# Normalizing the node rows in the edge stage, and summing row and attention on TensorE

## What was changed

LayerNorm and ReLU of the node rows move into the edge stage: in every second edge step one group of 512 rows of x is loaded, normed by VectorE and ScalarE, and stored to a new DRAM tensor `h_nodes`. The residual stage loads these rows in the place of x. GpSimd's addition is gone: TensorE multiplies the normed rows and the attention with the identity, one after the other into the same PSUM tile, where it had transposed their sum. The copy of the edge counts moves ahead of the reciprocal, and the lags of the residual stage's steps are shorter.

```diff
+        def nodes(eng, fn):
+
+            def at(s):
+                if s.index % 2 == 0:
+                    fn(Step(eng, s.index // 2, s.index // 4, s.index // 2 % 2, 0, s.index // 2 == NG, NODE_SIZES, 2))
+            return at
...
+                def load_nodes(s):
+                    if s.had(2):
+                        sp.wait_ge(hn_ready, s.ago(2))
+                    sp.dma_start(xn[0:s.rows, s.slot, 0:s.tiles, :], node_rows(x, s)).then_inc(xn_landed[s.slot], 16)
+
+                def store_nodes(s):
+                    sp.wait_ge(hn_ready, s.done)
+                    sp.dma_start(node_rows(k["h"], s), hn[0:s.rows, s.slot, 0:s.tiles, :])\
+                        .then_inc(hn_stored[s.slot], 16)
+
+                walk(sp, EU, 2, [(0, load_attr), (0, nodes(sp, load_nodes)), (6, nodes(sp, store_nodes))], EDGE_SIZES,
+                     unrolled=True)
+                wait_stored(sp, hn_stored)
...
+                def node_stats(s):
+                    dve.wait_ge(xn_landed[s.slot], s.landed())
+                    for j in range(s.tiles):
+                        last = dve.bn_stats(stat_n[0:s.rows, s.slot, j, :], xn[0:s.rows, s.slot, j, :])
+                    last.then_inc(stat_n_ready, 1)
+
+                def node_mean_var(s):
+                    dve.wait_ge(stat_n_ready, s.done)
+                    for j in range(s.tiles):
+                        last = dve.bn_aggr(mv_n[0:s.rows, s.slot, j, :], stat_n[0:s.rows, s.slot, j, :])
+                    last.then_inc(mv_n_ready, 1)
+
+                def node_shift(s):
+                    dve.wait_ge(rstd_n_ready, s.done)
+                    if s.had(2):
+                        dve.wait_ge(hn_ready, s.ago(2))
+                    dve.scalar_tensor_tensor(shift_n[0:s.rows, s.slot, :], mv_n[0:s.rows, s.slot, :, 0], -1.0,
+                                             rstd_n[0:s.rows, s.slot, :], ALU.mult, ALU.mult)\
+                        .then_inc(shift_n_ready, 1)
...
-                walk(dve, EU, 2, [(4, choose_second), (4, score_and_compare), (2, stats), (2, one_hots),
-                                  (3, choose_first), (4, messages), (2, mean_var)], EDGE_SIZES, unrolled=True)
+                walk(dve, EU, 2, [(4, choose_second), (4, score_and_compare), (4, nodes(dve, node_shift)), (2, stats),
+                                  (3, nodes(dve, node_stats)), (2, one_hots), (3, choose_first), (4, messages),
+                                  (3, nodes(dve, node_mean_var)), (2, mean_var)], EDGE_SIZES, unrolled=True)
...
+                def node_scale(s):
+                    act.wait_ge(mv_n_ready, s.done)
+                    act.activation(lnvar_n[0:s.rows, s.slot, :], mv_n[0:s.rows, s.slot, :, 1], ACT.Ln,
+                                   bias=k["eps"][0:s.rows, :]).then_inc(ln_n_ready, 1)
+                    act.wait_ge(ln_n_ready, s.done)
+                    act.activation(rstd_n[0:s.rows, s.slot, :], lnvar_n[0:s.rows, s.slot, :], ACT.Exp, scale=-0.5)\
+                        .then_inc(rstd_n_ready, 1)
+
+                def node_norm(s):
+                    act.wait_ge(shift_n_ready, s.done)
+                    if s.had(2):
+                        act.wait_ge(hn_stored[s.slot], s.landed_before())
+                    for j in range(s.tiles):
+                        last = act.activation(hn[0:s.rows, s.slot, j, :], xn[0:s.rows, s.slot, j, :], ACT.Relu,
+                                              bias=shift_n[0:s.rows, s.slot, j:j + 1],
+                                              scale=rstd_n[0:s.rows, s.slot, j:j + 1])
+                    last.then_inc(hn_ready, 1)
...
-                walk(act, EU, 2, [(0, norm), (2, group_sums), (0, evacuate), (1, weights), (0, queries), (1, places)],
+                walk(act, EU, 2, [(0, norm), (2, group_sums), (1, nodes(act, node_scale)), (0, evacuate), (1, weights),
+                                  (0, queries), (1, places), (2, nodes(act, node_norm))],
                      EDGE_SIZES, unrolled=True)
...
-                        sp.wait_ge(h_ready, free)
-                    sp.dma_start(xg[0:s.rows, s.slot, 0:s.tiles, :], node_rows(x, s))\
-                        .then_inc(x_landed[s.slot], 16)
+                        sp.wait_ge(turned, free)
+                    sp.dma_start(h[0:s.rows, s.slot, 0:s.tiles, :], node_rows(k["h"], s))\
+                        .then_inc(h_landed[s.slot], 16)
                     if s.had(R):
                         sp.wait_ge(attn_ready, free)
+                        sp.wait_ge(counts_ready, free)
                     sp.dma_start(acc[0:s.rows, s.slot, 0:s.tiles, :], node_rows(k["table"], s))\
                         .then_inc(acc_landed[s.slot], 16)
...
+                    if s.had(R):
+                        pool.wait_ge(turned, free)
                     pool.tensor_tensor(
                         attn[0:r, s.slot, 0:n, :].rearrange("p t (h d) -> p t h d", h=H),
                         acc[0:r, s.slot, 0:n, 0:D].rearrange("p t (h d) -> p t h d", h=H),
                         weight_inv[0:r, s.slot, 0:n, :].unsqueeze(3).broadcast_to([r, n, H, DH]), ALU.mult)\
                         .then_inc(attn_ready, 1)
-                    pool.wait_ge(h_ready, s.done)
-                    pool.wait_ge(attn_ready, s.done)
-                    if s.had(R):
-                        pool.wait_ge(turned, free)
-                    pool.tensor_tensor(h1[0:r, s.slot, 0:n, :], h[0:r, s.slot, 0:n, :],
-                                       attn[0:r, s.slot, 0:n, :], ALU.add).then_inc(h1_ready, 1)
...
-                def stats(s):
...
-                    dve.wait_ge(x_landed[s.slot], full)
-                    for j in range(n):
-                        last = dve.bn_stats(stat[0:r, s.slot, j, :], xg[0:r, s.slot, j, :])
-                    last.then_inc(stats_ready, 1)
+                    dve.tensor_copy(cols(k["in_deg"], s, 4), acc[0:r, s.slot, 0:n, CCOL]).then_inc(counts_ready, 1)
                     dve.wait_ge(weight_ready, s.done)
                     dve.reciprocal(weight_inv[0:r, s.slot, 0:n, :], weight[0:r, s.slot, 0:n, :])\
                         .then_inc(inv_ready, 1)
-                    dve.wait_ge(stats_ready, s.done)
-                    dve.sem_inc(held, 1)
-                    dve.tensor_copy(cols(k["in_deg"], s, 4), acc[0:r, s.slot, 0:n, CCOL])
-                    for j in range(n):
-                        last = dve.bn_aggr(mv[0:r, s.slot, j, :], stat[0:r, s.slot, j, :])
-                    last.then_inc(mv_ready, 1)
-
-                def norm_shift(s):
-                    r, n = s.rows, s.tiles
-                    dve.wait_ge(rstd_ready, s.done)
-                    dve.scalar_tensor_tensor(shift[0:r, s.slot, 0:n], mv[0:r, s.slot, 0:n, 0], -1.0,
-                                             rstd[0:r, s.slot, 0:n], ALU.mult, ALU.mult)\
-                        .then_inc(shift_ready, 1)
 
                 def measure(s):
                     dve.wait_ge(h1T_ready, s.done)
@@ -1200,31 +1244,10 @@
                     of = resident_cols(k, s) if s.kept else h1T[:, s.slot, 0:s.width]
                     dve.bn_stats(stat_cols(k["bn1"], s), of).then_inc(h1T_measured, 1)
 
-                walk(dve, NG, R, [(1, norm_shift), (0, stats), (4, measure)], NODE_SIZES, KEPT)
+                walk(dve, NG, R, [(0, weights), (3, measure)], NODE_SIZES, KEPT)
 
...
-                walk(act, NG, R, [(1, norm), (0, norm_scale), (3, evacuate)], NODE_SIZES, KEPT)
+                walk(act, NG, R, [(0, evacuate)], NODE_SIZES, KEPT)
 
             @block.tensor
             def _(pe):
                 def turn(s):
                     r = s.rows
-                    free = s.ago(2)
-                    pe.wait_ge(h1_ready, s.done)
+                    full, free = s.landed(), s.ago(2)
+                    pe.wait_ge(h_landed[s.slot], full)
+                    pe.wait_ge(attn_ready, s.done)
                     if s.had(2):
 
                         pe.wait_ge(h1T_ready, free)
                     for j in range(s.tiles):
-                        last = pe.transpose(banks[s.bank][:, j * r:(j + 1) * r], h1[0:r, s.slot, j, :],
-                                            k["ident"][0:r, 0:r])
+                        to = banks[s.bank][:, j * r:(j + 1) * r]
+                        pe.matmul(to, h[0:r, s.slot, j, :], k["ident"][0:r, 0:r], start=True, stop=False)
+                        last = pe.matmul(to, attn[0:r, s.slot, j, :], k["ident"][0:r, 0:r], start=False,
+                                         stop=True)
                     last.then_inc(turned, 1)
```

More of the change, by code:

```diff
@@ L261, in build @@
         k["g"] = dram("g", (N, D))
+        k["h"] = dram("h_nodes", (N, D))
         k["order"] = nc.dram_tensor("order", (P * T, 2), I32, kind="Internal").ap()
@@ L320, in build @@
                 edge_stages(nc, k, x, edge_attr)
-            residual_stage(nc, k, x)
+            residual_stage(nc, k)
             mlp_stage(nc, k)
@@ L607, in edge_stages @@
```

(32 more changed lines are left out.)

## The program it belongs to

```python
h = relu(layernorm(x))                      # x: 50000 x 128 fp32
# L0: attention over 50000 edges, sorted by dst
Q, K, V, E = h @ Wq, h @ Wk, h @ Wv, edge_attr @ We      # 8 heads of 16
score = exp(clip((K[src] * Q[dst] / 4 * E).sum(-1), -5, 5))
attn = segment_sum(V[src] * score, dst) / (segment_sum(score, dst) + 1e-6)
h1 = h + attn                               # the residual of this study
y = batchnorm(h1); z = y + relu(y @ W1 + b1) @ W2 + b2; x = x + batchnorm(z)
# L1: a graph convolution of relu(layernorm(x)) over the same edges, by degree
```

## Where the time went without the edit

| | |
|---|---|
| median of 3 runs | 3696.81 us (3695.02 to 3698.23) |
| the profiled execution's own time | 3701.33 us |
| its span | 3698.5 us |
| busy: PE, DVE, ACT, POOL | 65%, 69%, 51%, 68% |
| HBM read, written | 253.23 MB, 178.64 MB |

### Profiler output for the unedited kernel

The page is one execution under the profiler, slowest core; times in us unless marked ns, Lnnn a source line. Parts: engine busy times, 40 slices in busy tenths (PEclk is TensorE's granted clock), DMA queues, the critical chain, the costliest instruction groups (busy, mean ns, idle before and its releaser), DMA issues. The chain is left out here.

```text
span 3698.5 us, 64066 instructions
## 1 busy us (share of the span) xinstructions
PE 2412.5 (65%) x12933; PEld 1805.2 (49%) x12933; DVE 2563.4 (69%) x9937; ACT 1891.1 (51%) x5510; POOL 2501.3 (68%) x2263
## 2 busy tenths in 40 slices
PE   4566666666666666666633338998333777887898
PEld 3444545554455454545422223443222656677888
DVE  9666666666666666666669995666887445566998
ACT  0344444444444444444448883443999012346887
POOL 0677777777777777777757777775750777774343
PEclk9888888888888888888865558999555689999999
DMA  8233333333333333333335670144599223344576
GB/s 324 53 60 61 60 61 59 63 61 60 62 61 60 60 60 62 60 60 61 60 102 178 226 248 12 43 153 139 180 331 344 61 81 100 119 137 141 169 250 224
DMA packets 288199, 435.09 MB, mean 118 GB/s; under 512 B 58830, under 2 KB 135790, under 8 KB 284594
## 3 DMA queue, kind: packets, MB, share of 16 engines
q1 hardware_dynamic: 165232, 299.69, 24.0%
q0 software_dynamic: 106336, 106.13, 17.0%
q10 hardware_dynamic: 16354, 26.27, 2.0%
HBM read 253.23 MB, written 178.64 MB: 117 GB/s over the span
## 5 line engine op out<-in xcount | busy, mean ns | idle before, releaser
L661 POOL DMA_INDIRECT rows_in<-in_x_dram,ends x782 | 767.0, 981 | 346.6 <-issue 237.1
L667 POOL DMA_INDIRECT table<-group,target x391 | 630.9, 1614 | 149.8 <-issue 125.3
L1606 POOL DMA_INDIRECT order<-pair,order_at x391 | 375.3, 960 | 154.7 <-issue 130.9
L1735 PE MATMUL bank<-e_g,e_hot 128*128 x2344 | 397.4, 318 | 122.9 <-DVE e_hot L1696 108.7
L902 ACT ACTIVATE h<-rows_in,negmean 128x128 f32<-128x128 f32 (+1 forms) x782 | 249.8, 390 | 427.3 <-DVE negmean L714 427.3
L1676 POOL DMA_INDIRECT e_g<-g,e_order x391 | 375.3, 960 | 122.0 <-issue 108.8
L1696 DVE TENSOR_SCALAR e_hot<-e_wide,e_key,block_base 128x256 f32<-128x256 f32 x586 | 264.7, 452 | 239.2 <-PE bank L1735 103.8
L1735 PEld LDWEIGHTS bank<-e_g,e_hot 128*128 128x128 f32 x2344 | 334.7, 208 | 185.8 <-issue 166.0
L1007 PE MATMUL bank<-message,same 128*128 128x144 f32 (+1 forms) x782 | 182.9, 368 | 252.1 <-DVE message L779 249.7
L990 PE MATMUL bank<-Wkv,hT 128*128 128x256 f32 (+1 forms) x782 | 293.1, 461 | 74.8 <-ACT hT L929 74.8
L703 DVE BATCH_NORM_STATS2 stat<-rows_in 128x6 f32<-128x128 f32 (+1 forms) x782 | 170.5, 280 | 223.4 <-DMA rows_in<-in_x_dram,ends 222.6
(11 more groups left out here) (228 smaller groups left out, 7323.5 us busy)
## 6 DMA issues: line engine op xcount, KB each, us to landing
table<-a_zeros SPq DMA_DIRECT2D x26, 1084.5 KB
b_acc<-table SPq DMA_DIRECT2D x97, 288.0 KB
attr<-in_edge_attr_dram SPq DMA_DIRECT2D x195, 128.0 KB
b_xg<-in_x_dram SPq DMA_DIRECT2D x97, 256.0 KB
d_xg<-in_x_dram SPq DMA_DIRECT2D x97, 256.0 KB
g<-d_g SPq DMA_DIRECT2D x97, 256.0 KB, 3.9
sums<-e_acc ACTq DMA_DIRECT2D x97, 256.0 KB
f_total<-sums SPq DMA_DIRECT2D x97, 256.0 KB
```

What stands on the lines that cost most here:

```text
L661: pool.indirect_dma_start(rows_in[0:s.rows, s.slot, j, end, :], None, x, bass.IndirectOffsetOnAxis(ends[0:s.rows, 2 * s.index + j, end:end ...
L667: pool.indirect_dma_start(table, bass.IndirectOffsetOnAxis(target[0:s.rows, 2 * s.index + j:2 * s.index + j + 1], 0), group[0:s.rows, s.sl ...
L1606: pool.indirect_dma_start(k["order"], bass.IndirectOffsetOnAxis(k["order_at"][0:r, t:t + 1], 0), k["pair"][0:r, t, :], None).then_inc(stor ...
L1735: last = pe.matmul(spans[:, bass.ds(bank + 4 * c, 4), :].rearrange("p a n -> p (a n)"), hot[:, i % HR, c * P:(c + 1) * P], rows, start=Fal ...
```

## Forecast, written ahead of the run

Edge stage bound by GpSimd's indirect DMA queue, residual stage by VectorE, then DMA. Residual stage 2.0 x 42 plus 2.5 x 56, about 225 us, some 87 us less; edge stage 10 us more: 3620 us, range 3590 to 3660.

## On the chip

Faster: a run takes 3.0% less time than it did.

The kernel takes 3588.51 us (median of 4 runs, 3587.16 to 3592.61) against 3697.38 us before; the ratio is 0.9703, 95% interval 0.9691 to 0.9715.

A forecast was written before the change was run, and what follows sets the result against it.

The forecast's parts named there:

- VectorE as the bound: Residual stage before the change: VectorE, busy 49.7 of 50 us, sets the pace, 3.1 us per group.
- 951 ns shift: Residual stage: the change takes the shift, with the row statistics and their aggregation, from VectorE, leaving about 1.4 us per group.
- eight real matmuls per group: Residual stage, TensorE: each costs about twice a transpose, near 3.4 us per group at half clock, 1.7 at full clock.
- The rival: Residual stage: PE stays at half clock, 3.4 us per group, 333 us in all, kernel about 3725 us; slower given 0.05.
- DMA's floor: Residual stage: DMA's share means at least 1.7 us per resident group, 2.4 us per stored one; 2.5 x 56 counted.
- The 42 groups that stay in SBUF: Residual stage, resident groups: DMA sets at least 1.7 us per group; 2.0 x 42 counted.
- the stage before: Residual stage before the change: 3.1 us per group, about 306 to 316 us for 98 groups.
- The edge stage: Edge stage: VectorE and ScalarE work fits; two more 256 KB transfers per 18 us may delay gathers and scatters, 10 us.

## Review

### Why the direction was right and the size was not

**What the time came from.** The main cause is that the residual stage's ring through three engines is gone. Before, a group's addition on GpSimd (1.26 us) held VectorE's small shift until it ended; only then came ScalarE's norm (1.65 us), and then the next addition: 3.20 us from one addition to the next in the timeline, and 318.5 us for the stage with its 98 groups of 512 node rows. Moving the norm to the edge stage takes two members out of the ring, and TensorE's sum takes the third. Each alone breaks it, and each alone uncovers another engine: with the sum alone moved the stage takes 267.4 us, ScalarE being busy 46 to 49 of 50 us, and the kernel 3647.07 us; with the norm alone moved it takes 253.5 us, at GpSimd's two passes of 2.44 us per group, and the kernel 3647.89 us. Both together take 200.5 us, and the kernel 3588.51 us. The shorter lags and the earlier copy of the counts were not run alone; what they are worth is not shown.

**VectorE as the bound: wrong reading, right direction.** The prediction called the stage bound by VectorE, took its 49.7 busy us of 50 for work and let its 951 ns shift go with the norm. Some 775 of these 951 ns were waiting beside GpSimd's addition: with the addition gone and the norm still there, the same instruction took 176 ns. So the addition, for which the prediction wrote down no gain of its own, was worth about half. The small instruction ended with the other engine's large one, and the profile counted its wait as busy. That the direction came out all the same is in part luck: the change took away the addition as well as the norm, and the forecast time was added up from other limits. The Trainium skill, "SBUF — State Buffer", section "Who interferes with whom", says that a VectorE instruction with two SBUF inputs contends with a GpSimd instruction that reads SBUF. The shift has two, and the trace agrees: 951 ns beside the addition, 176 ns without.

**TensorE: right, on a loose estimate.** The prediction put eight real matmuls per group, in the place of four transposes, at 1.7 us at the full clock; they cost 1.78 us. Its rows allow other sums: four transposes were busy 1.11 us at half clock (17.83 us for 16 groups), and twice as many instructions at twice the cost would be 4.5 us, or 2.2 us at the full clock. So that it came so near is in part luck. The rival, that TensorE stays at half clock and the stage takes 333 us, didn't come: the windows show a granted clock of 1.00 (2.4 GHz) with TensorE busy 50 of 50 us, where it had been 0.50 (1.2 GHz) with 17.8 of 50.

**DMA's floor: the step that failed.** The prediction took DMA's busy share of 0.78 for a fill level: 0.78 of the 3.1 us per group gave 2.4 us per stored group as the least that DMA can do, and 2.5 was put down. Measured were 2.03 us, at up to 403 GB/s; by the share, 258 GB/s at 0.78, 331 GB/s would have been all. The share is no fill level: with the norm alone moved it stood at 0.97 with 328 GB/s, while GpSimd set the pace and the queues still had room for 403. That DMA is the limit of these groups at 2.03 us was shown by taking work away: with half of TensorE's matmuls left out they stayed at 2.0 us and DMA at 405 GB/s, and with half of their normed rows not loaded, 672 KB per group in place of 800 KB, they fell to 1.78 us, and the stage from 200.5 to 187.3 us. The 42 groups that stay in SBUF were put too high as well, at 2.0 us where the same reading of the share gave at least 1.7; they took 1.78 us, and TensorE was their limit. In sum: 56 groups at 2.03 in place of 2.5 are 26 us, and 42 resident groups at 1.78 in place of 2.0 are 9 us; against that stand 12 us of filling and emptying that the sum had left out (200.5 less 42 x 1.78 and 56 x 2.03). That is 23 of the 31 us by which the forecast was too high. The rest is mostly the stage before, which the forecast put at some 312 us and which took 318.5, and 2 us of the edge stage.

**The edge stage: about right.** The prediction put 10 us on the edge stage for two more transfers of 256 KB per 18 us. In the trace the edge stage ends 7.6 us later, and from 300 to 1800 us its scatters wait 17.2 us in place of 4.1 for the one before to land. With the edge stage's part of the change alone the kernel took 3712.87 us against 3698.22, and its edge stage ended 8.1 us later; with the same work but without the transfers it was 3701.85 against 3695.95, and 2.7 us. So by the traces transfers were the larger part, and not all of it.

### What to carry to other kernels

Before an engine at 99% is called the limit, look in the timeline for small instructions on it that last far longer than the same form does elsewhere, and at what ends with them: a ring through several engines can look like one full engine. It can also come back once the next limit is gone: with half of TensorE's matmuls left out, VectorE stood at 49.81 of 50 us again, and one instruction of 188 ns took 715 ns beside GpSimd's pass. Two changes that break the same ring may each gain only half, as here 51 and 65 of 118 us in the stage, because each leaves another limit; judge them together. Don't get a DMA floor from a busy share; take the highest GB/s that the kernel shows with transfers of that kind, and try it by taking bytes away.

### What the runs showed of the hardware

The share of DMA busy time did not scale with bytes all the way: it was 0.78 at 258 GB/s, 0.97 at 328 GB/s, and 1.05 at 403 GB/s, in stretches that move loads and stores of the same sizes at different paces. The first two come to 331 and 338 GB/s for a full share, the third to 384, so a share of 0.97 still left room. The highest rate, 405 GB/s over 80 us, stands below the 435 GB/s which the Trainium skill, "DMA: Bandwidth & Descriptors", section "Where 436 GB/s comes from", gives for the fabric. It is above the figure of about 358 GB/s that this section gives as binding between HBM and SBUF, so for this one core the measurement decides.

TensorE's granted clock was 0.50 (1.2 GHz) while it was busy 22 of 50 us with four transposes per group, and 1.00 (2.4 GHz) while it was busy 38 to 50 of 50 us with eight real fp32 matmuls per group. With four real matmuls per group it was 1.00 in the resident groups, busy 35 of 50 us, and then 0.89 and 0.84 in the stored ones, busy 33 and 35.
